# Bias terms of a dense chain as one matmul on a diagonal of roots, five groups under way, deeper buffers in two edge passes

## The edit

1. Dense bias terms. Before: the roots of a group (128 rows x 4) were transposed on TensorE into the shared bank, copied by ScalarE to four partitions, and multiplied as four 128-column matmuls against a matrix that holds the bias in one of its rows. After: ScalarE writes four 128x128 diagonal matrices of roots (identity times a per-partition scale) into the group's own buffer, and TensorE adds the bias with one 512-column matmul against the bias spread over all partitions.
2. The shared bank is gone. The sums go to the group's own bank, so that the second dense product now comes after them and waits for their reader. LANES goes from 4 to 5.
3. The dense ELU has its -1 folded into biases; instruction counts stay.
4. In the last GAT layer's edge pass the bound of the ELU moves from VectorE (a minimum) to ScalarE (Relu, then Exp).
5. The SAGE and relation passes hold three chunks instead of two (DEEP), and the relation pass is split into two independent step lists per chunk.
6. ORDER is written anew for all stages.

```diff
-LANES = 4
-SHARED = 4
+LANES = 5
...
-    def tensor_flip(self, pe, b, n):
-        pe.wait_ge(self.rooted[n], self.rooted.at(n, b))
-        self.wait_shared(pe, b, n)
-        self.nc.tensor.transpose(self.roots(), self.root[:, b % LANES, n, :], self.w.ident[:, :]).then_inc(self.flipped[n], 1)
-
     def tensor_bias(self, pe, b, n):
         k = b % LANES
-        pe.wait_ge(self.flip_kept[n], self.flip_kept.at(n, b))
-        for j in range(T):
-            last = self.nc.tensor.matmul(self.bank(k)[:, self.tile(j)], self.w.picks[:, n, j, :], self.w.rootT[:, k, :],
-                                         start=False, stop=j == T - 1)
-        last.then_inc(self.biased[n], 1)
+        drew = self.pool_drew if pool_draws(b) else self.act_drew
+        pe.wait_ge(drew[n], drew.at(n, self.turn[b]))
+        self.nc.tensor.matmul(self.bank(k), self.w.spread_bias[:, n, :], self.E[:, k, :], start=False, stop=True
+                              ).then_inc(self.biased[n], 1)
...
-        self.tensor_flip(pe, b, 0)
-        yield
         self.tensor_bias(pe, b, 0)
         yield
-        pe.wait_ge(self.kept[0], self.kept.at(0, b))
-        nc.tensor.matmul(self.bank(k), w.self_loop[:, :], self.A[:, k, :], start=True, stop=False)
-        yield
         pe.wait_ge(self.squared[1], self.squared.at(1, b))
-        self.wait_shared(pe, b, MEANS)
         for j in range(T):
-            last = nc.tensor.matmul(self.sums()[:, j:j + 1], self.E[:, k, self.tile(j)], w.ones_col[:, :],
+            last = nc.tensor.matmul(self.sums(k)[:, j:j + 1], self.E[:, k, self.tile(j)], w.ones_col[:, :],
                                     start=True, stop=True)
         last.then_inc(self.spread[0], 1)
         yield
-        self.tensor_flip(pe, b, 1)
+        pe.wait_ge(self.kept[0], self.kept.at(0, b))
+        pe.wait_ge(self.valued[0], self.valued.at(0, b))
+        nc.tensor.matmul(self.bank(k), w.self_loop[:, :], self.A[:, k, :], start=True, stop=False)
         yield
         self.tensor_bias(pe, b, 1)
...
-    def scalar_flipped(self, act, b, n):
-        act.wait_ge(self.flipped[n], self.flipped.at(n, b))
-        self.nc.scalar.activation(self.w.rootT[0:T, b % LANES, :], self.roots(), ACT.Copy).then_inc(self.flip_kept[n], 1)
+    def scalar_diagonal(self, act, b, n):
+
+        k = b % LANES
+        act.wait_ge(self.rooted[n], self.rooted.at(n, b))
+        for j in range(T):
+            last = self.nc.scalar.activation(self.E[:, k, self.tile(j)], self.w.ident[:, :], ACT.Copy,
+                                             scale=self.root[:, k, n, j:j + 1])
+        last.then_inc(self.act_drew[n], 1)
...
 # dense ELU
-        engine.tensor_scalar(self.E[:, k, :], self.E[:, k, :], 1.0, -1.0, ALU.min, ALU.add).then_inc(self.lowered[l], 1)
+        engine.tensor_scalar(self.E[:, k, :], self.E[:, k, :], 1.0, None, ALU.min).then_inc(self.lowered[l], 1)
...
 # last GAT layer, edge pass, ScalarE
+            if final:
+                nc.scalar.activation(side(s, i), summed_rows, ACT.Relu, bias=w.last_bias[:, 0:1], scale=-1.0
+                                     ).then_inc(exped[0], 1)
...
+        def bound(s):
+            act.wait_ge(exped[0], exped.at(0, c, s))
+            nc.scalar.activation(side(s, i), side(s, i), ACT.Exp, scale=-1.0).then_inc(lowered[0], 1)
...
 # relation pass
-    S, G, M = take(2, ROWS), take(2, ROWS), take(RELS, ROWS)
-    Y, YT, R = take(4, T, D), take(4, ROWS), take(4, T, D)
+    S, G, M = take(DEEP, ROWS), take(DEEP, ROWS), take(RELS, ROWS)
+    Y, YT, R = take(2 * DEEP, T, D), take(2 * DEEP, ROWS), take(4, T, D)
...
-    run_lines(nc, beside, e.chunks, sync, tensor, scalar, gpsimd, vector, last)
+    run_lines(nc, beside, e.chunks, (sync, sync_own), (tensor, tensor_own), (scalar, scalar_own), gpsimd, (vector, vector_own), last)
```

More of the change, by code:

```diff
@@ L197 @@
+            "aArtrA",
     },
@@ L217 @@
+            "qnqnpopnrqrqnpoqqroropqooporrsspqprpqspsqqsrsqttqartastraarttbrbarabsbtsbbasstsbstaccttacctatbcacdad"
+            "abddcb",
     },
@@ L576, in bias_rows, with pool_draws @@
                      stop=False)
-MEANS = 2
-TENSOR_STEPS = 13
-SHARED_STEPS = {6: 0, 9: MEANS, 10: 1}
-def shared_uses():
-    uses, steps = [], {}
-    for stage in ORDER:
-        for letter in stage.get("tensor", ""):
-            if letter.islower():
-                group, step = steps.get(letter, (ord(letter) - ord("a"), 0))
-                if step in SHARED_STEPS:
-                    uses.append((group, SHARED_STEPS[step]))
-                steps[letter] = (group, step + 1) if step + 1 < TENSOR_STEPS else (group + LETTERS, 0)
-    return uses
+SCALAR_ELU = range(0, 0)
+POOL_DIAGONALS = (range(0, 0),)
+def pool_draws(b):
+    return any(b in groups for groups in POOL_DIAGONALS)
 class DenseLine:
@@ L616, in __init__ @@
         self.turned, self.taken, self.joined, self.kept, self.relued = (sig.make(1) for _ in range(5))
-        self.layered, self.exped, self.lowered, self.elued = (sig.make(GAT_LAYERS) for _ in range(4))
+        self.layered, self.exped, self.lowered, self.bounded, self.elued = (sig.make(GAT_LAYERS) for _ in range(5))
         self.centred, self.squared, self.reduced = sig.make(2), sig.make(4), sig.make(3)
         self.spread, self.valued, self.logged, self.rooted = sig.make(1), sig.make(2), sig.make(4), sig.make(4)
-        self.flipped, self.flip_kept, self.biased = (sig.make(2) for _ in range(3))
+        self.biased, self.act_drew, self.pool_drew = (sig.make(2) for _ in range(3))
         self.shifted, self.outed = sig.make(1), sig.make(1)
-        uses = shared_uses()
-        self.shared_before = dict(zip(uses[1:], uses))
+        turns = {True: [], False: []}
+        for b in range(self.groups):
+            turns[pool_draws(b)].append(b)
+        self.turn = {b: n for groups in turns.values() for n, b in enumerate(groups)}
     def rows(self, table, g):
@@ L630, in bank, with sums @@
         return self.ps[:, k, :]
-    def sums(self):
-        return self.ps[:, SHARED, P:P + T]
-    def roots(self):
-        return self.ps[0:T, SHARED, 0:P]
+    def sums(self, k):
+        return self.ps[:, k, 0:T]
     @staticmethod
@@ L756, in scalar @@
                 act.wait_ge(self.reduced[2], self.reduced.at(2, b - LANES))
-            nc.scalar.activation(self.E[:, k, :], self.bank(k), ACT.Exp, bias=w.gat_bias[:, l:l + 1]
-                                 ).then_inc(self.exped[l], 1)
+            if b in SCALAR_ELU:
+                nc.scalar.activation(self.E[:, k, :], self.bank(k), ACT.Relu, bias=w.line_bias[:, 1, l:l + 1], scale=-1.0
+                                     ).then_inc(self.exped[l], 1)
+                yield
+                act.wait_ge(self.exped[l], self.exped.at(l, b))
+                nc.scalar.activation(self.E[:, k, :], self.E[:, k, :], ACT.Exp, scale=-1.0).then_inc(self.bounded[l], 1)
+            else:
+                nc.scalar.activation(self.E[:, k, :], self.bank(k), ACT.Exp, bias=w.line_bias[:, 0, l:l + 1]
+                                     ).then_inc(self.exped[l], 1)
         yield
@@ L764, in scalar @@
         self.scalar_root(act, b, 0, self.raw[:, k, 0, :], 0.5)
-        yield
-        self.scalar_flipped(act, b, 0)
+        if not pool_draws(b):
+            yield
+            self.scalar_diagonal(act, b, 0)
         yield
@@ L775, in scalar @@
         self.scalar_root(act, b, 1, self.V[:, k, 0, :], 0.5)
-        yield
-        self.scalar_flipped(act, b, 1)
+        if not pool_draws(b):
+            yield
+            self.scalar_diagonal(act, b, 1)
         yield
@@ L794, in low @@
         engine.wait_ge(self.exped[l], self.exped.at(l, b))
-        engine.tensor_scalar(self.E[:, k, :], self.E[:, k, :], 1.0, -1.0, ALU.min, ALU.add).then_inc(self.lowered[l], 1)
+        engine.tensor_scalar(self.E[:, k, :], self.E[:, k, :], 1.0, None, ALU.min).then_inc(self.lowered[l], 1)
     def gpsimd(self, b):
-        pool, k = self.nc.gpsimd, b % LANES
+        nc, w, pool, k = self.nc, self.w, self.nc.gpsimd, b % LANES
         yield
         pool.wait_ge(self.elued[2], self.elued.at(2, b))
-        self.nc.gpsimd.tensor_tensor(self.XT[:, k, :], self.XT[:, k, :], self.E[:, k, :], ALU.add).then_inc(self.joined[0], 1)
+        nc.gpsimd.tensor_tensor(self.XT[:, k, :], self.XT[:, k, :], self.E[:, k, :], ALU.add).then_inc(self.joined[0], 1)
+        if pool_draws(b):
+            for n in range(2):
+                yield
+                pool.wait_ge(self.rooted[n], self.rooted.at(n, b))
+                nc.gpsimd.tensor_tensor(tiles_of(self.E[:, k, :]), w.ident[:, :].unsqueeze(1).broadcast_to([P, T, D]),
+                                        self.root[:, k, n, :].unsqueeze(2).broadcast_to([P, T, D]), ALU.mult
+                                        ).then_inc(self.pool_drew[n], 1)
     def vector_reduce(self, dve, b, n, which):
@@ L823, in vector @@
         dve.wait_ge(self.reduced[0], self.reduced.at(0, b))
```

(128 more changed lines are left out.)

572 lines of the change are left out of this document (272 added, 300 removed).

## The program it belongs to

```python
edge_index = jnp.stack([src, dst])
x = _layernorm(x + gat(x, edge_index, W, att_src, att_dst, bias))        # three GAT layers with ELU
x = _layernorm(x + sage(x, src, dst, L1_W, L1_b))                        # [x, mean of neighbours] @ W.T + b
x = _layernorm(x + rel(x, L2_weight, self_loop, L2_bias, edge_index, edge_type_8, 100000))  # relu(sum + x @ self_loop + bias)
x = _layernorm(x + att(x, src, dst, Wq, bq, Wk, bk, Wv, bv, Wo, bo))     # 8 heads, @ Wo.T + bo
```

## Baseline

| what | value |
|---|---|
| median of three runs | 4835.12 us (4819.91 to 4836.12) |
| the profiled execution | 4824.25 us, span 4822.5 us |
| TensorE matmul (PE) busy | 4018.8 us, 83% of the span |
| VectorE (DVE) busy | 3738.7 us, 78% |
| ScalarE (ACT) busy | 2856.9 us, 59% |
| GpSimd (POOL) busy | 2642.5 us, 55% |
| mean granted TensorE clock | 0.932 of full speed |

### Its profile

The page is one execution under the profiler, slowest core; times in us unless marked ns, Lnnn a source line. Parts: engine busy times, 40 slices in busy tenths (PEclk is TensorE's granted clock), DMA queues, the critical chain, the costliest instruction groups (busy, mean ns, idle before and its releaser), DMA issues. The chain is left out here.

```text
span 4822.5 us, 70778 instructions
## 1 busy us (share of the span) xinstructions
PE 4018.8 (83%) x21307; PEld 2747.4 (57%) x21307; DVE 3738.7 (78%) x9183; ACT 2856.9 (59%) x7332; POOL 2642.5 (55%) x2517
## 2 busy tenths in 40 slices
PE   2999987888888699988766776899999999988876
PEld 1677764566655466665544444677766666644433
DVE  4556657988866689976689989887778888867776
ACT  0677754655565466665546666787755555544444
POOL 1777777887677233357625544544342232237776
PEclk9999987999999799999977888999999999988898
DMA  1555533765533268843336655566644444333322
GB/s 44 152 153 159 151 106 91 157 170 162 155 87 92 62 189 216 215 129 87 87 106 177 175 164 156 155 179 174 172 116 119 116 116 117 110 92 86 87 87 62
DMA packets 746079, 630.68 MB, mean 131 GB/s; under 512 B 76107, under 2 KB 612003, under 8 KB 745702
## 3 DMA queue, kind: packets, MB, share of 16 engines
q1 hardware_dynamic: 682982, 523.82, 38.0%
q0 software_dynamic: 62720, 102.33, 8.6%
HBM read 362.39 MB, written 265.06 MB: 130 GB/s over the span
## 5 line engine op out<-in xcount | busy, mean ns | idle before, releaser
L1216 POOL DMA_INDIRECT edge_rows<-dram_normed_rows,list_last x588 | 588.0, 1000 | 784.4 <-PE banks L1224 524.7
L723 PE MATMUL banks<-centre,line_turned 128*128 128x128 f32 x3136 | 462.2, 295 | 134.2 <-POOL line_turned L801 86.8
L723 PEld LDWEIGHTS banks<-centre,line_turned 128*128 128x128 f32 x3136 | 417.7, 206 | 232.3 <-POOL line_turned L801 122.9
L806 DVE TENSOR_REDUCE line_sums<-line_elu 128x4 f32<-128x512 f32 x588 | 396.6, 678 | 156.5 <-ACT line_elu L745 143.1
L757 ACT ACTIVATE line_elu<-banks,gat_bias 128x512 f32<-128x512 f32 x588 | 399.0, 681 | 188.6 <-PE banks L690 185.2
L670 PEld LDWEIGHTS banks<-line_roots,bias_picks 128*128 128x128 f32 x3136 | 416.8, 203 | 145.7 <-ACT line_roots L738 100.8
L670 PE MATMUL banks<-line_roots,bias_picks 128*128 128x128 f32 x3136 | 450.0, 290 | 48.1 <-ACT line_roots L738 47.7
L801 POOL TENSOR_TENSOR line_turned<-line_turned,line_elu 128x512 f32<-128x512 f32 x196 | 261.4, 1334 | 406.0 <-DVE line_elu L817 388.1
L690 PE MATMUL banks<-line_elu,gat_weights 128*128 128x512 f32 x784 | 430.0, 635 | 35.2 <-DVE line_elu L817 30.1
L1216 POOL DMA_INDIRECT edge_rows<-dram_gat_rows,list_last x392 | 379.8, 969 | 135.1 <-issue 118.7
L795 DVE TENSOR_SCALAR line_elu<-line_elu 128x512 f32<-128x512 f32 x588 | 303.5, 520 | 187.6 <-ACT line_elu L757 182.5
(11 more groups left out here) (308 smaller groups left out, 10040.8 us busy)
## 6 DMA issues: line engine op xcount, KB each, us to landing
edge_rows<-dram_normed_rows SPq DMA_DIRECT2D x245, 256.0 KB, 4.1
dram_gat_rows<-gat_rows SPq DMA_DIRECT2D x196, 264.0 KB, 3.3
line_rows<-in_x SPq DMA_DIRECT2D x196, 256.0 KB
dram_normed_rows<-edge_rows SPq DMA_DIRECT2D x196, 256.0 KB
out<-line_turned SPq DMA_DIRECT2D x195, 256.0 KB, 2.6
gat_state<-dram_gat_state SPq DMA_DIRECT2D x147, 256.0 KB, 4.0
dram_gat_state<-x_turned SPq DMA_DIRECT2D x98, 256.0 KB
dram_gat_state<-gat_state SPq DMA_DIRECT2D x98, 256.0 KB
```

Of the source, the lines that this page charges most:

```text
L723: last = self.nc.tensor.matmul(self.bank(k)[:, self.tile(j)], self.XT[:, k, self.tile(j)], self.w.centre[:, :], start=True, stop=True)
L806: self.nc.vector.tensor_reduce(self.raw[:, k, n, :], tiles_of(self.E[:, k, :]), AX.X, ALU.add).then_inc(self.reduced[n], 1)
L1216: nc.gpsimd.indirect_dma_start(dst[:, j, :], None, table, bass.IndirectOffsetOnAxis(ap=index[:, c * T + j:c * T + j + 1], axis=0)).then_in ...
```

## On the chip

The edit saved 1.0% of the run time.

The changed kernel takes 4776.18 us (median of four runs, 4769.63 to 4792.2) against 4830.83 us for the kernel before on the same chip: a ratio of 0.9895, with a 95% interval of 0.9869 to 0.9921. That is 54.7 us less, where 116 us less (4715 us) was forecast. The time lies inside the stated range of 4630 to 4805 us and the direction is right, but the gain is under half of the forecast one.

A forecast was written before the change was run, and what follows sets the result against it. TensorE was taken to set the time over most of the span. From 4835 us, 110 us of saved TensorE work and 10 us for the other parts came off, giving 4715 us, with a range of 4630 to 4805 us.

The forecast's parts named there:

- TensorE sets the time: Over most of the span TensorE was taken to bound the kernel: busy 83% of it, 239.6 of 241 us in the relation stage.
- about 110 of the 141 us are real: Dense bias terms: of 141 us of TensorE work saved, about 110 us was taken to come off the kernel's time.
- 141 us were reckoned: TensorE's dense bias work: 111 us of transposes and 450 us of small matmuls go, 420 us of 512-column matmuls come.
- Latency hardly changes: Dense group's chain: a transpose and a copy go, four short ScalarE steps come, so latency was taken as nearly unchanged.
- The rival that the prediction named: GAT and SAGE stages: 540 us more makes ScalarE hold up the fixed order; about 4880 us; slower by over 0.5% 0.08.
- The term of 10 us: Fifth group shortening TensorE's waits, ELU bound off VectorE in the last GAT layer, deeper relation-stage buffers: 10 us gain together.
- ScalarE's work fits on average: ScalarE: about 540 us more for diagonal tiles, to about 3400 us, some 72% of the span; nearly full from 3133 us.
- The bound that leaves VectorE: Last GAT layer: moving the bound helps the stretch where VectorE leads, 220.6 us against 170.6; counted within the joint 10 us.

## Review

### Why the prediction was right in direction and wrong in size

**The main cause of the gain is the fifth group under way, not the TensorE work saved.** The prediction held that TensorE sets the time and that 110 us of its saved work would come off it. Two comparisons speak against it. First, the old kernel with the new bias form alone, in its old order with four groups under way, gives TensorE the same smaller work as the changed kernel and took 4896.2 us, 68 us more than the kernel before. The changed kernel has the same bias form and took 4776.2 us: the 120 us between them come from the rest of the change, of which the moved ELU bound is worth 22. Second, with one and the same scheduler writing the order, the changed kernel takes 5255.0 us with four groups under way and 5138.8 us with five, 116 us less, while the old kernel takes 5244.45 us: without the fifth group the whole rest of the change gains nothing there.

**The step that made the forecast too high: "about 110 of the 141 us are real".** In the old kernel with its old order, leaving the transposes out took 34 us off TensorE's busy time and gained 7 us; merging the bias matmuls as well took 46 us off, and the gain of 3 us is not clear of noise. In the changed kernel, 62 us more TensorE work cost 21 us. An engine that is 83% busy passed on at most a fifth of its savings in the old order and a third in the new one. The size was off too: 141 us were reckoned, and TensorE's busy time fell by 56. The prediction took a line's busy time as what its removal saves: 111.2 us for 392 transposes, and 30 us for merging small matmuls. But lines overlap in the records: all matmul groups of the trace before add up to 4704.5 us, and their union is 4018.8. The Trainium skill (Perfetto Trace Analysis, Identifying the Most-Contended Engine) says that matmul busy share is not a good measure of how near the limit one is, as matmuls are pipelined. The trace agrees that they overlap, by the 686 us between sum and union.

**"Latency hardly changes" priced at nothing what cost 68 us.** In the old kernel with the new bias form alone, TensorE waited 191.0 us for the diagonals, where it had waited 47.7 us for the turned roots and 43.0 us for the roots. Four tile draws in a row stand in each group's chain twice where one transpose and one 0.26 us copy stood. The rival that the prediction named, ScalarE holding up a fixed order and about 4880 us, is what the bias form does by itself. The fifth group and the rewritten order take it back: in the changed kernel that wait is 31.2 us.

**The term of 10 us was far too small.** The prediction gave the fifth group, the moved ELU bound and the deeper buffers 10 us together, by TensorE's waits at two lines; the runs give the whole rest of the change 120 us. So the forecast added 110 and 10 us of gain, and the runs show 68 us lost and 120 us gained. The two errors have opposite signs and in part cancel: that the direction came out right and the time fell inside the range is luck.

**What the fifth group does.** In the two stages in which only GpSimd has edge work, no engine was full before the change (TensorE 238.59 of 284.18 us in the first). A group took 12.8 and 13.0 us there before, 13.6 us in both with the new bias form alone, and 12.6 and 12.2 us in the changed kernel. Where no engine is full, the pace is the time that a group is under way divided by the number of groups: under the one scheduler a group is under way for 66 us with four and 75 us with five, which makes 16.4 and 14.9 us a group in the first of the two stages. With four groups the diagonal draws showed in the time, by their length or as load on ScalarE, which no run with four groups separates. With five they no longer do: drawing one diagonal tile instead of four, which leaves 308 us of ScalarE's work out and shortens each group's chain, gave 4775.17 us against 4776.18. In these stages the fifth group pays for the draws and gives little more.

**What links the fifth group to the bias form is a PSUM bank.** The old form needed a bank for the turned roots and the sums beside four dense banks and three for the edge passes. Roots drawn as diagonals need none, and the sums moved into the group's own bank, so the eighth bank could carry a fifth group. The Trainium skill (PSUM — Partial Sum Buffer, Specifications (TRN2)) gives 8 banks of 512 fp32 values per partition; both kernels use all eight.

**That ScalarE's work fits on average was right.** The forecast was 540 us more on ScalarE; 370 came, as a diagonal tile takes 0.32 us and not 0.41.

**The bound that leaves VectorE is a second cause, and was underpriced.** Put back on VectorE in the changed kernel, it costs 22 us (4797.76 us), and the last GAT layer's stage goes from 548.22 to 574.63 us. That VectorE leads in that stage was read rightly from the profile; the size was buried in the 10 us.

**What stays open.** The fixed orders differ everywhere, so these parts do not simply add, and no run separates the fifth group from the tuned order that was written for it. Taken back one at a time in the changed kernel, TensorE's saved work costs 21 us and the ELU bound 22. The 116 us of the fifth group come from orders 8% slower than the tuned ones, which have a long stretch of dense work alone at the end (416.0 us with four, 252.6 with five), where the number of groups counts most; in the tuned order it may be worth less. The deeper buffers in the SAGE and relation passes and the split of the relation pass were not tried by themselves. The relation stage, where TensorE is 96 to 98% busy before and after, shows no gain per unit of work from them.

### What to carry to other kernels

When several independent groups share engines in a fixed order and no engine is full, ask first what limits the number of groups under way; here it was a PSUM bank that a small helper step held, and the group that it made room for was worth more than all the TensorE work removed. Do not price a removed TensorE line by its own busy time: look at how much the engine's union, the time in which it is busy at all, can shrink, and then whether the stage follows that engine at all. And work moved to an idle engine still has a latency, which a chain with few groups under way feels at once.

### What the runs showed of the hardware that was not expected

- A 128x128 fp32 copy with a per-partition scale, SBUF to SBUF on ScalarE, takes 0.32 us of the engine's time when four follow each other (495.1 us for 1568, 390 ns each in the records), and 0.39 us when one is drawn by itself (152.1 us for 392, in the run with one tile). The same shape with a bias as well took 0.41 us (160.5 us for 392).
- Merging four 128-column fp32 matmuls into one of 512 columns saved 450.0 - 430.9 = 19 us over 392 uses in the groups' busy time between the kernels before and after, 0.05 us each, and 449.7 - 436.1 = 14 us in the old order without its transposes, though it took 250 us of weight loads away (2727.4 us in the kernel before without its transposes, 2477.6 us with the merge as well). TensorE's union moved 12 us between those two runs (3984.8 to 3972.7) and the time did not fall (4821.6 to 4825.35): most of the weight loads had been hidden.
